# Four chain steps at a time between the dense rounds, and new costs in the planner

**Trace summary.** The page is one execution under the profiler, slowest core; times in us unless marked ns, Lnnn a source line. Parts: engine busy times, 40 slices in busy tenths (PEclk is TensorE's granted clock), DMA queues, the critical chain, the costliest instruction groups (busy, mean ns, idle before and its releaser), DMA issues.

```text
span 830.7 us, 7994 instructions
## 1 busy us (share of the span) xinstructions
PE 544.0 (65%) x2442; PEld 261.8 (32%) x2442; DVE 753.1 (91%) x1264; ACT 422.1 (51%) x279; POOL 578.2 (70%) x609
## 2 busy tenths in 40 slices
PE   1665899000007777787776869899888999999600
PEld 1553467000003333332322323333333333334400
DVE  8999999989998999989999999999999998988952
ACT  3885313620581577666686796557555576400000
POOL 1650377777777777777777777767777777777774
PEclk9999799555558999989989989999999999999855
DMA  8590023223648656555556565566555665332363
GB/s 250 150 258 28 16 71 98 72 71 96 215 103 277 168 143 179 170 152 174 159 143 189 166 159 164 172 211 198 177 174 175 198 216 196 118 103 79 104 210 103
DMA packets 114071, 126.77 MB, mean 153 GB/s; under 512 B 19176, under 2 KB 96470, under 8 KB 113885
## 3 DMA queue, kind: packets, MB, share of 16 engines
q1 hardware_dynamic: 95090, 86.33, 34.3%
q0 software_dynamic: 18752, 38.98, 16.2%
q10 hardware_dynamic: 186, 0.96, 0.3%
HBM read 86.46 MB, written 40.57 MB: 153 GB/s over the span
## 4 chain that ended last, share of the span: by engine, by line
DVE 27%; PE 20%; issue 19%; POOL 2%; DMA 1%; POOLq 0%; DVEq 0%
PE ps L889 20%; DVE acc L1374 16%; DVE maxima L1318 6%; DVE hT L1327 2%; POOL hT L745 1%; DVE hT L1341 1%; POOL rows L766 1%; DVE hT L1431 1%; DVE hT L1332 1%; DMA running_max<-maxima 0%; DMA hT<-running_max,end_row 0%; POOLq L198 0%; DVE hT L1433 0%; DVE M L1346 0%; PE ps L877 0%
## 5 line engine op out<-in xcount | busy, mean ns | idle before, releaser
L766 POOL DMA_INDIRECT rows<-near_table,idx x503 | 502.0, 998 | 201.8 <-issue 132.3
L1374 DVE TENSOR_TENSOR acc<-ps,acc 128x1924 f32<-128x1924 f32 x196 | 347.8, 1781 | 27.1 <-PE ps L889 26.8
L889 PE MATMUL ps<-ohs,near 128*128 128x481 fp8e3 x1404 | 319.2, 381 | 63.9 <-DVE acc L1374 59.3
L622 ACT ACTIVATE ohs<-ohs,spike 128x6272 fp8e3<-128x6272 uint8 x36 | 197.8, 5513 | 68.4 <-DMA ohs<-winners 68.4
L889 PEld LDWEIGHTS ps<-ohs,near 128*128 128x128 bf16 x1404 | 133.8, 100 | 249.2 <-DVE acc L1374 81.1
L1318 DVE SCALAR_TENSOR_TENSOR maxima<-maxima,fresh,rows 128x128 f32<-128x128 f32 x503 | 175.1, 348 | 16.3 <-DMA rows<-near_table,idx 6.2
L617 ACT ACTIVATE hT<-k,off 128x1600 bf16<-128x1600 int16 (+6 forms) x49 | 65.8, 1391 | 129.7 <-DVE hT L1332 129.7
L889 PE MATMUL ps<-sorts_mem,near 128*128 128x481 fp8e3 x507 | 116.1, 382 | 23.3 <-DVE acc L1374 22.1
L622 ACT ACTIVATE sorts_mem<-sorts_mem,spike 128x6272 fp8e3<-128x6272 uint8 x13 | 71.7, 5514 | 20.6 <-DMA sorts_mem<-winners 20.6
L889 PEld LDWEIGHTS ps<-sorts_mem,near 128*128 128x128 bf16 x507 | 48.6, 101 | 90.5 <-DVE acc L1374 30.0
L877 PE MATMUL ps<-flags,ones 128*128 128x14 f32 x2 | 0.6, 368 | 104.6 <-DVE spare L1352 104.6
(11 more groups left out here) (200 smaller groups left out, 429.8 us busy)
## 6 DMA issues: line engine op xcount, KB each, us to landing
running_max<-maxima SPq DMA_DIRECT2D x63, 512.0 KB, 3.6
ohs<-winners SPq DMA_DIRECT2D x36, 784.0 KB, 6.5
sorts_mem<-winners SPq DMA_DIRECT2D x13, 784.0 KB, 6.1
rows<-near_table,idx POOLq DMA_INDIRECT x503, 2.8
acc<-in_x SPq DMA_DIRECT2D x6, 512.0 KB, 6.6
near_table<-acc SPq DMA_DIRECT2D x12, 256.0 KB, 5.0
base<-in_x SPq DMA_DIRECT2D x1, 2744.0 KB
out_x<-hT SPq DMA_DIRECT2D x12, 224.0 KB
```

Source lines behind the costliest of these rows:

```text
L622: nc.scalar.activation(oh[t % OHS], oh_bytes[t % OHS], ACT.Abs_reciprocal_sqrt, bias=spike[:, 0:1], scale=float(SPIKE), saturate=False).th ...
L766: nc.gpsimd.indirect_dma_start(rows[:, n % (SLOTS * GATHERS), :], None, near_table[:, :], bass.IndirectOffsetOnAxis(idx[:, n:n + 1], 0)).t ...
L889: last = nc.tensor.matmul(bank(4 * (n % 2) + c - UNITS[r][0])[:, 0:CHUNK], near[:, t, part, :], oh[t % OHS][:, at:at + CHUNK], start=part ...
L1374: V.tensor_tensor(into, found[:, 0:z - a, 0:CHUNK], into, ALU.max).then_inc(max_done, 1)
```

**Starting point.**

- measured, median of 3: 832.35 us (832.15 to 834.92)
- profiled execution, its time: 832.35 us
- its span: 830.7 us
- VectorE busy: 753.1 us, 91%
- GpSimd busy: 578.2 us, 70%
- TensorE busy: 544.0 us, 65%
- chain steps L1318: 503, 348 ns each
- gathers L766: 503, 998 ns each

**Reference program.**

```python
h = jnp.maximum(_layernorm(x), 0.0)
x_i, x_j = h[dst], h[src]
msg = jnp.concatenate([x_i, x_j - x_i], axis=-1) @ W.T + b
out = jax.ops.segment_max(msg, dst, num_segments=6250)
return x + jnp.where(jnp.isfinite(out), out, 0.0)
```

**Patch.** Up to four steps may stand behind one piece instead of two. The planner takes every step at 0.355 us (before: 0.26 for the first behind a piece and 0.38 for the next), and every dense round at 0.05 us more. Nothing else differs.

```diff
-LANDING, MARGIN, MOST_STEPS = 4.6, 1.5, 2
-STEP, NEXT_STEP = 0.26, 0.38
+LANDING, MARGIN, MOST_STEPS = 4.6, 1.5, 4
...
         for r in range(4):
-            pieces += [("round", (2.1, 1.6, 1.6, 1.6)[r], 1.26)]
+            pieces += [("round", (2.15, 1.65, 1.65, 1.65)[r], 1.26)]
...
             if landed[n] + MARGIN > now:
                 break
-            now += NEXT_STEP if here else STEP
+            now += 0.355
             done.append(now)
             here.append(n)
             n += 1
```

**Forecast.** The prediction took GpSimd's issue of gathers to bound the kernel: 832.35 us, minus 4 for fewer waits for steps, plus 1 for later, closer stores, about 829 us; it predicted 829.5 us, range 824 to 839.

**Outcome.** Run time went up by 0.91%.

The changed kernel takes 840.1 us (838.05 to 842.98) against 832.15 us for the kernel before, measured beside it: ratio 1.0091, 95% interval 1.0079 to 1.0104, so 8 us slower. The profiled execution took 839.78 us, with a span of 838.1 us.

A forecast was written before the change was run, and what follows sets the result against it.

The forecast's parts named there:

- GpSimd sets the end of the kernel before: Whole gather path: GpSimd's issue of 552 gathers, one per 1.25 us, sets the end, 690 of 727 us; not VectorE.
- about 4 us would be won on GpSimd's path: GpSimd's waits for chain steps: steps standing earlier take away most of 5.5 us lost, about -4 us.
- bunching would cost 14 us of VectorE time among the rounds: Dense rounds: four steps cost 0.14 us more than two pairs, up to 14 us over some 400 steps.
- the last round would end near 788 us: End of the dense rounds on VectorE: near 788 instead of 776 us, with fewer steps left behind.
- dearer steps in bunches: Steps among the dense rounds: fours instead of pairs cost VectorE up to 14 us.
- waits of VectorE for TensorE: Dense rounds: gaps of four steps hardly starve VectorE, whose waits were 26.8 us; 2 us added.
- lateness stays hidden until about 800 us: Tail: later dense rounds stay hidden behind the final gathers until about 800 us; 13 joins take 1.4 us each.
- The way to the slower side that I named, 842 us: VectorE waits for unlanded rows, rounds pass 800 us, joins and stores trail: about 842 us; slower by over 0.5%, chance 0.25.

**Why the prediction was wrong.**

**Main cause.** VectorE became what sets the end. Its last dense round ended at 810.0 us instead of 776.2, and 28 us of steps, joins and stores stand behind it. Two more numbers show it. GpSimd waits for the block of four gathers two before it to land; with that wait moved to the block three before, pairs with the new prices fall by 16.5 us (837.9 to 821.5 us), but the changed kernel stays at 840.2 us. And with that looser wait fours against pairs, with as many steps in the order, cost 18.7 us, while the last round ends at 809.6 instead of 783.0 us. What makes the rounds late is the bunching: fours with the old prices, with only 8 more steps ahead of the last round's end than in the kernel before, ended the rounds at 804.7 us and took 839.7 us.

GpSimd is close behind, though. With a third of its matmuls left out the changed kernel ended its rounds 15 us sooner, at 794.8 us, and still took 838.7 us (one run): GpSimd issued its last final gather at 827.3 us, and VectorE waited for rows. Of the changed orders only pairs together with the looser wait ran faster than the kernel before.

**That GpSimd sets the end of the kernel before: right.** There it issued its last final gather at 820.9 us and VectorE waited 12.5 us for the rows of four joins. With a third of the matmuls left out that kernel took 832.04 us (one run), no less, though its rounds ended 20 us sooner.

**That about 4 us would be won on GpSimd's path, as steps would come sooner: wrong.** The profile put 15.4 us of its waits down to chain steps. The long ones were waits for a late landing of the block of gathers two before: the five gaps of over 0.7 us ahead of a block end 0.76 us behind such a landing, with the slot free for 3 to 8 us already. They went only where that wait was loosened. The steps did not come sooner either: the 301st ended at 529.1 us in the changed kernel and at 526.2 us before it. With pairs and the new prices it ended at 513.0 us, and GpSimd's last final gather still came later, at 829.7 us.

**That bunching would cost 14 us of VectorE time among the rounds: right in kind, and near in size.** I took four steps together to cost 0.14 us more than two pairs, and they do so nearly (1.43 against 1.30 us). Net of waits for TensorE, the steps cost 20.6 us more in the changed kernel, from first gather to last round, 16.0 as work with less overlap and 4.6 as short gaps between dependent steps. Some 5.9 of that is the 18 steps more that were done by then, at 0.33 us each, so 15 us is bunching. About 11 of the 15 us lie among the rounds, for which I had given 14 as the most; the rest comes ahead of the first round, where I had priced nothing.

**That the last round would end near 788 us: wrong, by 22 us, and this is the step that failed.** The last round came 33.8 us later than in the kernel before, and I had allowed 12 us in all, as 14 was an upper bound. I had put the steps that move ahead of the rounds and the overlap lost by other work at nothing, and the waits for TensorE too small:

| term of the 33.8 us | predicted, at most | measured |
|---|---|---|
| dearer steps in bunches | 14 | 15 |
| more steps ahead of the last round | 0 | 6 |
| waits of VectorE for TensorE | 2 | 8 |
| rounds and other work, less overlap | 0 | 5 |

The measured terms are differences of start-to-next-start times between the two traces, from the first gather to the last round. The waits for TensorE of a round that follows a round rose by 14.4 us, those of a round that follows steps fell by 7.1 us. In the timeline the third of three rounds without steps between them starts after a wait of 0.55 us for its matmuls. With a third of the matmuls left out, the median distance from a round of 1443 columns to a round right behind it fell from 1.84 to 1.57 us (from 500 us on). The Trainium skill, page "Perfetto Trace Analysis", section "Optimization Strategy", reads a gap that keeps returning on the engine that should be full as a sign that buffers may be short; here two rounds fill PSUM, and 39 waits of this kind stand in the trace of the changed kernel against 16 before. TensorE's granted clock has a small part at most: among the rounds it stood at 1.2 GHz for 58 us instead of 44 us, but of the 7 us by which these two kinds of waits grew only 1.5 us came in or just behind such a stretch (within 3 us), and the others at 2.4 GHz.

I also priced nothing for the 100 steps ahead of the first round. That round starts at 263.4 us instead of 255.7 us, so nearly 8 us of the delay had come about before it, in the sorting and moving that the gathers also run beside. A pair turned into a four loses an overlap there just as well: in pairs, with the same 100 steps ahead of it, the first round started at 256.6 us.

**That lateness stays hidden until about 800 us: right.** The rounds ended 10 us past that mark, and the time rose by 8 us. The way to the slower side that I named, 842 us, had the right end (rounds past 800 us, joins and stores behind the final gathers) and another cause: VectorE never waited for a row in the changed kernel. It did so with pairs and the new prices, 19.0 us in 13 waits, and that kernel took 837.9 us.

**The prices alone.** They are slow too, in another way: with pairs VectorE comes close to the gathers, and GpSimd waits for late landings, so that its last gather comes 8.7 us later. Either half of the change alone costs about as much as both: 837.9 us with the new prices and pairs, 839.7 us with the old prices and fours, 840.1 us with both. Why landings hold GpSimd up more often with these prices is not shown. That the one-hot loads then fall on the last gather of a block more often is the reading that fits one trace (15 slow last gathers against 3 between 500 and 660 us by the DMA packets, 16 against 10 by the semaphores), and no run moved the loads to prove it.

**What to carry to other kernels.**

Where small dependent work is slotted between large pieces, keep it in small portions: what a portion costs is its own chain of latencies, the overlap lost at each place left empty, and the waits of the other engine whose buffers are filled for an even pace. Before you count a wait as won, check what had been done when it began: a wait on several semaphores shows the one that moved last, and here a step was named where a DMA was waited for. And price both ends of a kernel: the engine that waits in the tail has slack, and a change may spend it all. Here the rounds ended at 776.2 us and would have done no harm until about 800 us, some 24 us by estimate; the change took 33.8 us.

**What the runs showed of the hardware.**

A step that needs the one before it starts about 0.385 us after that one's start, though a round that needs neither starts 0.08 us before the previous instruction ends (1.57 us against a length of 1.65). The Trainium skill, page "Perfetto Trace Analysis", section "Optimizing Scalar/DVE Operations", says that the half of the profiled latency that acknowledges the writes overlaps with the next instruction; the trace agrees in kind, with 0.08 us of overlap where nothing depends and none where a step needs the one before it.

A gather of 64 KB landed in about 3 us, and in 4.5 to 6.3 us beside a load of 784 KB. In the kernel before, gathers issued in the first microsecond behind the issue of such a load took 5.0 us on average, those issued 6 to 8 us behind it 2.3 us. Allowing three blocks of gathers in flight instead of two brought GpSimd from one gather per 1.35 us to one per 1.25 us between 500 and 600 us, with the same order of work. The kernel before was not tried with three, so what the new prices are worth under the looser wait is open.
